# Start of the feed-forward: its first eight tiles listed ahead of time by GpSimd, the table of the others made between them

### What is the reference?

```python
h = layernorm(x) * (1 + ca) + sa
q, k, v = split(h @ qkv_w + qkv_b)                  # 16 heads of 8
qp, kp = relu(q @ proj), relu(k @ proj)             # 64 features a head
ctx = einsum(qp, cumsum(kp * v)); norm = einsum(qp, cumsum(kp))
x = x + ga * ((ctx / (norm + 1e-6)) @ out_w + out_b)
h = layernorm(x) * (1 + cb) + sb
e = argmax(h @ gate_w.T + gate_b + expert_bias)     # one expert per token
x = x + gb * (relu(h @ w1[e] + b1[e]) @ w2[e] + b2[e])
```

### What does the change do?

GpSimd lists the first eight feed-forward tiles from the counts of the first 57 token tiles, in small operations between its steps 61 to 65, and takes only whole tiles. SyncE loads these eight tiles without waiting for the padding or the rest of the table. The feed-forward's first stages are interleaved with steps 65 and 66 on TensorE, ScalarE and VectorE, and VectorE makes the table of the other 64 tiles between the feed-forward's tiles 0 to 3. All eight paddings are written by SyncE. The core of the diff:

```diff
+EARLY = FUNROLL
+LIST_AT = TILES - UNROLL
+SEEN = LIST_AT - 3
...
-            sp.wait_ge(s["table_steps"], PAD_I_KNOWN)
-            for e in PADS_BY_SP:
-                at = sp.value_load(pad_i[0:1, e:e + 1], min_val=0, max_val=EXPERTS * REGION - P)
-                sp.dma_start(dispatch[bass.ds(at, P), :], pad_rows[:, :]).then_inc(s["pads_out_sp"], 16)
...
-            sp.wait_ge(s["table_steps"], ROWS_KNOWN)
...
+            sp.wait_ge(s["early_steps"], EARLY_ROWS)
+            for k in range(4):
+                sp.wait_ge(scattered[k], 16 * ((SEEN - 1 - k) // 4 + 1))
+            for u in range(FUNROLL):
+                at = first_row(u)
+                if u == 4:
+                    sp.wait_ge(s["o_ready"], TILES)
+                load_rows(at, u)
+            sp.wait_ge(s["table_steps"], PAD_I_KNOWN)
+            for e in range(EXPERTS):
+                at = sp.value_load(pad_i[0:1, e:e + 1], min_val=0, max_val=EXPERTS * REGION - P)
+                sp.dma_start(dispatch[bass.ds(at, P), :], pad_rows[:, :]).then_inc(s["pads_out"], 16)
...
+            sp.wait_ge(s["pads_out"], 16 * EXPERTS)
...
-            steps(pool, step, FIRST, LAST, lo=2)
...
+            steps(pool, step, FIRST, LIST_AT, lo=2)
...
+            js, wide = slice(0, EARLY), [P, EARLY, EXPERTS]
+            drain(step, LIST_AT + 1)
+            pool.wait_ge(s["seen"], 3)
+            early(g.tensor_tensor(seen_ee[:, :, :], upto[:, :, :], full_no[:, None, :].to_broadcast([P, EXPERTS, EXPERTS]), ALU.mult), False)
+            early(g.tensor_scalar(full_jump[:, :], full_no[:, :], -float(P), float(REGION), ALU.mult, ALU.add))
+            total(full_at[:, :], seen_ee[:, :, :])
+            early(g.tensor_tensor(full_behind[:, :, :], tile_no[:, js][:, :, None].to_broadcast(wide),
+                                  full_at[:, None, :].to_broadcast(wide), ALU.subtract))
+            drain(step, LIST_AT + 2)
+            early(g.tensor_scalar(full_behind[:, :, :], full_behind[:, :, :], 0.0, None, ALU.is_ge), False)
+            early(g.tensor_scalar(rows_a[:, js], tile_no[:, js], float(P), None, ALU.mult))
+            early(g.tensor_tensor(full_jumps[:, :, :], full_behind[:, :, :], full_jump[:, None, :].to_broadcast(wide), ALU.mult))
+            total(rows_f[:, js], full_jumps[:, :, :])
+            early(g.tensor_tensor(rows_a[:, js], rows_a[:, js], rows_f[:, js], ALU.add))
+            early(g.tensor_copy(rows_i[:, js], rows_a[:, js]))
+            assert n_early[0] == EARLY_ROWS, n_early[0]
+            drain(step, LIST_AT + 3)
+            total(exps_all[:, js], full_behind[:, :, :])
+            early(g.tensor_copy(exps_i[:, js], exps_all[:, js]), False)
+            assert n_early[0] == EARLY_EXPS, n_early[0]
+            early(g.tensor_scalar(cut[:, :], full_at[:, :], float(EARLY), None, ALU.min), False)
+            early(g.memset(nowhere[:, js], 0.0), False)
+            early(g.memset(used_next[:, EXPERTS - 1:EXPERTS], 0.0))
+            drain(step, TILES)
+            early(g.tensor_scalar(cut_off[:, :], cut[:, :], -float(EARLY), None, ALU.add), False)
+            early(g.tensor_tensor(used_next[:, 0:EXPERTS - 1], cut[:, 1:EXPERTS], cut[:, 0:EXPERTS - 1], ALU.subtract))
+            early(g.tensor_scalar(row_off[:, :], cut_off[:, 0:1], float(P), None, ALU.mult))
+            early(g.tensor_scalar(used_next[:, :], used_next[:, :], float(P), float(REGION), ALU.mult, ALU.add), False)
+            early(g.tensor_scalar(tile_row[:, :], tile_no[:, :], float(P), row_off[:, 0:1], ALU.mult, ALU.add), False)
+            assert n_early[0] == EARLY_DONE, n_early[0]
+            drain(step, TILES + 1)
+            drain(step, TILES + 2)
...
-            steps(act, step, FIRST, LAST)
...
-            act.wait_ge(s["table_steps"], PAD_I_KNOWN)
-            for e in PADS_BY_ACT:
-                at = act.value_load(pad_i[0:1, e:e + 1], min_val=0, max_val=EXPERTS * REGION - P)
-                act.dma_start(dispatch[bass.ds(at, P), :], pad_rows[:, :]).then_inc(s["pads_out_act"], 16)
+            steps(act, step, FIRST, TILES)
...
+                if isinstance(m, int) and m + 3 == EARLY:
+                    act.wait_ge(s["table_steps"], TABLES_DONE)
...
-            act.wait_ge(s["table_steps"], TABLES_DONE)
+            act.wait_ge(s["early_steps"], EARLY_EXPS)
             act.wait_ge(s["ffn_weights_in"], 16 * N_FFN_LOADS)
-            ffn_steps(act, ffn)
+            ffn_at(ffn, -3, -2)
+            drain(step, TILES + 1)
+            ffn_steps(act, ffn, -1)
...
+                if isinstance(n, int) and n == LIST_AT:
+                    dve.wait_ge(s["rank_steps"], 4 * SEEN)
+                    v.tensor_tensor(seen_i[:, :], filled[:, :], region_at[:, :], ALU.subtract).then_inc(s["seen"], 1)
...
-            steps(dve, step, FIRST + 1, LAST, lo=2)
...
-            dve.wait_ge(s["rank_steps"], 4 * TILES)
-            table(v.tensor_tensor(n_f[:, :], filled[:, :], region_at[:, :], ALU.subtract))
-            table(v.tensor_scalar(n_i[:, :], n_f[:, :], float(P - 1), None, ALU.add))
-            table(v.tensor_scalar(n_s[:, :], n_i[:, :], 7, None, ALU.logical_shift_right))
...
-            for e in range(EXPERTS):
-                table(v.tensor_scalar(jumps[:, :, e], tile_no[:, :], t_end[:, e:e + 1], t_jump[:, e:e + 1], ALU.is_ge, ALU.mult),
-                      e == EXPERTS - 1)
-            table(v.reduce_sum(rows_f[:, :], jumps[:, :, :], AX.X))
-            table(v.scalar_tensor_tensor(out=rows_a[:, :], in0=tile_no[:, :], scalar=float(P), in1=rows_f[:, :],
...
-            table(v.tensor_tensor(rows_i[:, :], rows_a[:, :], valid[:, :], ALU.mult), False)
...
-            table(v.tensor_tensor(behind[:, :, :], tile_no[:, :][:, :, None].to_broadcast([P, FTILES, EXPERTS]),
-                                  t_end[:, None, :].to_broadcast([P, FTILES, EXPERTS]), ALU.is_ge))
-            table(v.reduce_sum(exps_all[:, :], behind[:, :, :], AX.X))
-            table(v.tensor_tensor(exps_i[:, :], exps_all[:, :], valid[:, :], ALU.mult), False)
...
+                if isinstance(m, int) and m + 2 == EARLY:
+                    dve.wait_ge(s["table_steps"], TABLES_DONE)
...
-            ffn_steps(dve, ffn, lo=2)
+            dve.wait_ge(s["early_steps"], EARLY_EXPS)
+            ffn_at(ffn, -2)
+            drain(step, TILES + 1)
+            ffn_at(ffn, -1)
+            drain(step, TILES + 2)
+            js, wide = slice(EARLY, FTILES), [P, FTILES - EARLY, EXPERTS]
+            dve.wait_ge(s["rank_steps"], 4 * TILES)
+            table(v.scalar_tensor_tensor(out=n_i[:, :], in0=filled[:, :], scalar=float(P - 1), in1=region_at[:, :],
+                                         op0=ALU.add, op1=ALU.subtract))
+            table(v.tensor_scalar(n_s[:, :], n_i[:, :], 7, None, ALU.logical_shift_right))
+            table(v.tensor_copy(n_t[:, :], n_s[:, :]))
+            table(v.tensor_tensor(ee[:, :, :], upto[:, :, :], n_t[:, None, :].to_broadcast([P, EXPERTS, EXPERTS]), ALU.mult))
+            table(v.reduce_sum(t_end[:, :], ee[:, :, :], AX.X), False)
+            dve.wait_ge(s["early_steps"], EARLY_DONE)
+            table(v.scalar_tensor_tensor(out=t_jump[:, :], in0=n_t[:, :], scalar=-float(P), in1=used_next[:, :],
+                                         op0=ALU.mult, op1=ALU.add))
+            table(v.tensor_tensor(t_end[:, :], t_end[:, :], cut_off[:, :], ALU.subtract))
+            ffn_at(ffn, 0)
+            table(v.tensor_tensor(behind[:, :, :], tile_no[:, js][:, :, None].to_broadcast(wide),
+                                  t_end[:, None, :].to_broadcast(wide), ALU.is_ge), False)
+            table(v.tensor_scalar(valid[:, js], tile_no[:, js], t_end[:, EXPERTS - 1:EXPERTS], None, ALU.is_lt))
+            table(v.tensor_tensor(jumps[:, :, :], behind[:, :, :], t_jump[:, None, :].to_broadcast(wide), ALU.mult), False)
+            ffn_at(ffn, 1)
+            dve.wait_ge(s["table_steps"], n_table[0])
+            table(v.reduce_sum(rows_f[:, js], jumps[:, :, :], AX.X))
+            table(v.tensor_tensor(rows_a[:, js], rows_f[:, js], tile_row[:, js], ALU.add))
+            table(v.tensor_tensor(rows_i[:, js], rows_a[:, js], valid[:, js], ALU.mult), False)
+            assert n_table[0] == ROWS_KNOWN, n_table[0]
+            ffn_at(ffn, 2)
+            table(v.reduce_sum(exps_all[:, js], behind[:, :, :], AX.X), False)
+            table(v.tensor_scalar(nowhere[:, js], valid[:, js], -NOWHERE, NOWHERE, ALU.mult, ALU.add))
+            table(v.tensor_tensor(exps_i[:, js], exps_all[:, js], valid[:, js], ALU.mult), False)
+            assert n_table[0] == TABLES_DONE, n_table[0]
+            ffn_steps(dve, ffn, 3, lo=2)
...
-            steps(pe, step, FIRST, LAST)
...
+                    if isinstance(m, int) and m == -2:
+                        pe.wait_ge(s["ln2_steps"], 5 * (TILES - 1) + 1)
...
+                    if isinstance(m, int) and m == 1:
+                        pe.wait_ge(s["rank_steps"], 4 * (TILES - 1) + 2)
...
```

(90 more changed lines are left out.)

### What did one profiled run look like?

How to read it: one execution, slowest core, us unless ns; L and a number is a source line. 1 busy time by engine, 2 the same in 40 slices (tenths; PEclk the granted TensorE clock), 3 DMA queues, 4 the chain that set the end, 5 groups by cost and what they waited for, 6 DMA issues and landing times.

```text
span 732.4 us, 34164 instructions
## 1 busy us (share of the span) xinstructions
PE 677.2 (92%) x10144; PEld 592.0 (81%) x10144; DVE 601.3 (82%) x2346; ACT 508.4 (69%) x1380; POOL 403.9 (55%) x745
## 2 busy tenths in 40 slices
PE   3999999999999999999999999999994399999992
PEld 1388888888888888888888888888883399999992
DVE  7747888898888888888898888889876488888882
ACT  1268777777877877787777878777861277777771
POOL 2223555565455545555555555455543167777894
PEclk9999999999999999999999999999997599999997
DMA  3223445444454545444333434343431645555440
GB/s 77 68 48 91 129 113 139 120 132 115 134 130 109 140 113 137 113 129 115 99 102 109 118 98 110 108 107 98 109 80 46 191 116 142 138 145 136 134 126 14
DMA packets 118838, 81.99 MB, mean 112 GB/s; under 512 B 15887, under 2 KB 113441, under 8 KB 118800
## 3 DMA queue, kind: packets, MB, share of 16 engines
q1 hardware_dynamic: 111840, 63.20, 35.4%
q0 software_dynamic: 6528, 17.72, 6.6%
q10 hardware_dynamic: 432, 0.61, 0.3%
HBM read 49.87 MB, written 32.15 MB: 112 GB/s over the span
## 4 chain that ended last, share of the span: by engine, by line
PE 78%; DVE 9%; issue 7%; DMA 2%; ACT 1%; POOL 1%; SPq 1%; DVEq 1%; POOLq 0%; ACTq 0%
PE ring L1002 9%; PE ring L1010 9%; PE ring L1161 9%; PE o_ps L1027 7%; PE f_ps L967 5%; PE f_ps L1127 5%; PE o_ps L1171 4%; PE ring L1099 4%; PE f_ps L1171 4%; PE o_ps L1020 4%; DVE scoresT L666 3%; PE m_ps L1034 3%; PE m_ps L967 3%; PE m_ps L1109 2%; PE m_ps L1036 2%
## 5 line engine op out<-in xcount | busy, mean ns | idle before, releaser
L666 DVE TENSOR_TENSOR scoresT<-ring,causal 128x512 f32<-128x512 f32 x256 | 158.5, 680 | 2.4 <-PE ring L1002 2.4
L1002 PE MATMUL ring<-qfT,kfT 64*128 64x128 f32 x2048 | 133.3, 281 | 0.0
L1002 PEld LDWEIGHTS ring<-qfT,kfT 64*128 64x128 f32 x2048 | 120.9, 190 | 10.7 <-issue 10.7
L473 POOL TENSOR_TENSOR h_tmp<-xn,mod_bc 128x128 f32<-128x128 f32 x64 | 28.9, 452 | 158.1 <-DVE xn L791 128.2
L1010 PE MATMUL ring<-stack,proj_st 96*128 96x128 bf16 x1024 | 97.0, 222 | 4.4 <-DVE scoresT L666 0.4
L1010 PEld LDWEIGHTS ring<-stack,proj_st 96*128 96x128 bf16 x1024 | 67.3, 100 | 24.4 <-DVE scoresT L666 18.5
L533 ACT ACTIVATE qfT<-ring 128x512 f32<-128x512 f32 x128 | 75.8, 594 | 13.5 <-PE ring L1010 13.4
L496 POOL DMA_INDIRECT out_x<-spare,res_i x72 | 72.1, 1002 | 22.6 <-issue 19.5
L1027 PE MATMUL o_ps<-scoresT,vaug 128*32 128x128 f32 x2048 | 80.2, 273 | 0.0
L430 POOL DMA_INDIRECT dispatch<-stage,slot_i x64 | 65.8, 1027 | 24.4 <-issue 20.0
L540 ACT ACTIVATE kfT<-ring 128x512 f32<-128x512 f32 x128 | 70.0, 608 | 1.1 <-PE ring L1010 0.9
(11 more groups left out here) (200 smaller groups left out, 1799.0 us busy)
## 6 DMA issues: line engine op xcount, KB each, us to landing
parts_dram<-parts SPq DMA_DIRECT2D x192, 64.0 KB
stack<-parts_dram SPq DMA_DIRECT2D x64, 192.0 KB, 3.0
stack<-parts_dram SPq DMA_DIRECT2D x64, 128.0 KB, 3.1
xt<-dispatch SPq DMA_DIRECT2D x36, 200.0 KB, 2.5
qfT<-dispatch SPq DMA_DIRECT2D x36, 200.0 KB, 2.5
x_in<-in_L_attn_x SPq DMA_DIRECT2D x64, 64.0 KB, 2.4
stack<-parts_dram SPq DMA_DIRECT2D x64, 64.0 KB, 3.2
w_sb<-in_L_ffn_w SPq DMA_DIRECT2D x16, 256.0 KB, 3.1
```

What stands on the lines that cost most here:

```text
L666: v.tensor_tensor(scoresT[:, 4 * k:4 * k + 4, :], ring[:, (base + k) % 4, :].rearrange("p (j t) -> p j t", j=4), causal[:, None, :].to_bro ...
L1002: last = mm(ring[:, (base + 2 * G + h) % 4, P * (j % 4):P * (j % 4) + P], kfT[rows, j, :], qfT[u % 2][rows, j, :], start=True, stop=True, ...
```

### How long did it take before?

| | |
|---|---|
| time, median of 3 runs | 732.21 us (732.1 to 734.61) |
| the profiled execution's own time | 734.24 us |
| its span in the profile | 732.4 us |
| TensorE busy | 677.2 us (92%) |
| VectorE busy | 601.3 us (82%) |
| ScalarE busy | 508.4 us (69%) |
| GpSimd busy | 403.9 us (55%) |
| mean granted TensorE clock | 0.974 |

### What was expected?

The prediction took a chain of single steps to bound the handover to the feed-forward: third output at 579.8 us instead of 589.7, 9.9 us gained, nearly all kept, so 732.2 - 9.7 = 722.5 us, between 719 and 727.

### Faster or slower?

New time over old: 0.9859, so faster.

The changed kernel takes 724.1 us (median of 4 runs, 722.35 to 724.58), against 733.41 us (732.1 to 738.57) for the kernel before in the same session. The two medians differ by 9.3 us. The ratio estimated from all runs is 0.9859, with a 95% interval of 0.9836 to 0.9881, which is 10.3 us of 733.41. The profiled execution took 723.63 us with a span of 721.8 us, 10.6 us shorter than before.

The account below looks back on a forecast made before the run.

Parts of the forecast that it names:

- a chain of single steps bounds the kernel there: From the last token tile's gate transposition (562.0 us) through VectorE's table to the third feed-forward output (589.7), single steps follow one another.
- what is won at the third output reaches the end: TensorE is full from the third feed-forward output on, so nearly all of the 9.9 us gained there is kept.
- the first hidden layer, with copies and transpositions ahead of it, delays the table by 2.7 us to 569.3 us: Before the last gate's transposition, TensorE's added hidden layer (about 1.7 us), copies and transpositions make the last tile's ranking 2.7 us later.
- 5 us of table, 4.5 us of feed-forward work on VectorE and 1 us of waits: From the table's start at 569.3 us to the third feed-forward output at 579.8, with three tiles at about 1.5 us each.
- the sum: 569.3 + 5 + 4.5 + 1 = 579.8 us for VectorE's start on the third feed-forward output, in place of 589.7.
- the padding and the rows of tile 8 are not urgent: After the first eight feed-forward tiles: padding and rows for tile 8 are needed only some five tiles later.
- GpSimd's listing falls into its idle time: GpSimd's early listing of the first eight feed-forward tiles was claimed to fit into its idle time.
- TensorE might stay at half clock through eight tiles: Rival: table starves TensorE, 3.8 us per tile instead of 1.9; with listing delays, about 734 us; no chance of its own.
- table, padding and first loads together as one wait: Before the feed-forward: the change takes all three out of the chain; no separate sizes were given.

### Why was the prediction right?

The forecast was 722.5 us, a gain of 9.7 us; 724.1 us was measured.

The main cause of the gain (10.3 us by the ratio, 9.3 by the medians) is that the loads of the first eight feed-forward tiles no longer stand behind the table and the padding. With the list and the loads early but the table made in one piece, and nothing interleaved, the kernel still took 725.8 us, and the way from the last residual to the fifth feed-forward output was 7.3 us shorter than before, of 10.4 us in the changed kernel. With only the loads put back behind the table and the padding it took 736.35 us. That is 10.5 us more, but it overstates the early loads by 2 to 3 us, since all eight paddings then go through one queue ahead of the loads.

Making the table between the tiles adds 2 to 3 us to the gain: with the attention's last two steps done ahead of the feed-forward in both kernels, the same way took 24.71 us with the table between tiles and 27.37 us with it in one piece, and the medians are 723.89 and 725.8 us. Interleaving the feed-forward with those two steps gave nothing that can be measured (24.35 against 24.71 us).

- That a chain of single steps bounds the kernel there, and that what is won at the third output reaches the end: right. The third output came 9.5 us sooner, the fifth 10.35 us, the end of the span 10.6 us, and TensorE was full from 582.6 us on.
- That the first hidden layer, with copies and transpositions ahead of it, delays the table by 2.7 us to 569.3 us: it started at 569.22, so the size was right, but in part by luck. TensorE's new work made the last gate's transposition 1.8 us later (563.84 instead of 562.01 us); the hidden layer took 1.71 us of the chain, as estimated. The rest has a cause that the prediction did not name: VectorE did its share of the first hidden layer's activation and a weight copy (567.50 to 568.45 us) ahead of the last ranking.
- 5 us of table, 4.5 us of feed-forward work on VectorE and 1 us of waits, hence a third output at 579.8 us: it came at 580.14, again with two misses that nearly cancel. Of the 10.92 us from the table's start to that output VectorE was busy for 8.65 and idle for 2.27: less work than the 9.5 us of the sum, and more waiting than its 1 us. That VectorE sets the pace there was right.
- The sum stopped at the third output and assumed the steady pace from there. The third to fifth outputs came at 580.14, 581.63 and 583.10 us, 1.5 us apart instead of 1.9, because TensorE had caught up while VectorE finished the table (the fourth tile's output layer was done at 579.5 us, 2.1 us before VectorE took it): two steps at 1.5 us in place of 1.9 gained 0.8 us that the sum did not have.
- That the padding and the rows of tile 8 are not urgent: right, but by little. The load for tile 8 went out at 580.71 us and took 2.6 us (the median of these loads), and TensorE turned that tile at 584.26: by this estimate 0.9 us to spare. The prediction took five tiles for ample. In a kernel that held the first eight loads until the table's rows were known, the paddings behind them were late and TensorE stood for 4.36 us at this place.
- That GpSimd's listing falls into its idle time: right. Its busy time grew from 403.9 to 411.8 us, and its first operation on the last tile's normalised rows began at 560.78 us in both kernels.
- That TensorE might stay at half clock through eight tiles: it did not happen. The granted clock was back at full near 572 us, in the third tile's hidden layer.
- Where the prediction was coarse: it put table, padding and first loads together as one wait. The runs show that they are not one. The padding was over in time in the kernel before: on its chain SyncE passed the three waits for it in 0.03 us each. But the eight paddings from one queue, as the changed kernel issues them, take over 8 us; where the loads were put back behind them, the kernel took 736.35 us, 2 to 3 us more than before. The early loads take the first eight tiles out of their reach.

Not all of the gain needs loads ahead of the table. One kernel held the loads of the first eight whole tiles until the table's rows were known, and then issued each as soon as its own row was read, ahead of the paddings. Its way from the last residual to the fifth output was 30.57 us, against 34.71 before: 4.1 of the 10.4 us. Loading ahead of the table added 3.2 us (27.37 us with the table in one piece), and the table between tiles 2.7. Whether those 4.1 us could be kept with loads that wait for the table stays open, since that kernel lost them again at tile 8, behind the late paddings, and took 736.79 us.

### What carries over to other kernels?

Where a stage starts behind a table that needs all of the data, look for the part of the list that is already certain (here whole tiles after 57 of 64) and load that much early; it takes the table, the index reads and the load's landing out of the chain at once, and here eight tiles were enough to hide the rest. The order of reads and loads counts too: loads of whole tiles, which need no padding, each issued as soon as its own index was read, began 1.26 us after the start of the rows' last operation, where four reads and the waits for the padding took 4.02 us. Making the table itself cheaper, alone, brought its rows 0.9 us forward, too little to show in the time (ratio 1.0007). When such a wait is removed, follow what now runs beside the first tiles to its own deadline: the padding behind eight loads in one queue became the next wait where the loads waited for the table, and in the changed kernel it was about 0.9 us from becoming it.

### What was not expected of the hardware?

SyncE issued DMAs at a register's address 1.1 to 1.2 us apart, with the reading of the address between them; the issuing itself took 0.33 us. Eight paddings took 8.18 to 8.70 us on SyncE, where three each on SyncE and ScalarE side by side took 2.89 and 2.79 us. The Trainium skill, in the page Perfetto Trace Analysis, section DMA Optimizations, says that balancing transfers over the engines that can issue them may help if generating them is the bottleneck. The traces agree as far as spreading them shortens the issuing, by these numbers; they do not show that generating them was what took the time.

TensorE kept its full 2.4 GHz through the waits of 0.6 to 1.1 us from 574 to 582 us in the changed kernel (1.00 granted). In the kernel whose loads waited for the table it had lost it after standing for 4.36 us where the rows of tile 8 came late: it resumed at 1.2 GHz (0.50 granted from 595 to 598 us), and the next eight hidden-layer matmuls took 1.83 us instead of 0.89.
